# A second buffer for the activation blocks in the key and value projections of a two-sequence transformer layer

**Profile.** One profiled execution on the slowest core, in us unless ns is written; L12 is line 12 of the kernel. 1 busy time (PEld: TensorE's weight loads), 2 busy tenths in 40 slices (PEclk: granted clock), 3 DMA queues, 4 the chain that ended last, 5 costly groups with the idle time before them and its releaser, 6 DMA issues.

```text
span 2765.6 us, 30096 instructions; the slowest of 8 cores (2757.3 to 2765.6 us)
## 1 busy us (share of the span) xinstructions
PE 2109.6 (76%) x10176; PEld 712.4 (26%) x10176; DVE 835.0 (30%) x1369; ACT 1245.1 (45%) x1441; POOL 20.1 (1%) x27
## 2 busy tenths in 40 slices
PE   0027888788978897889667978888888888888835
PEld 0013322222322232223223323222322232223212
DVE  0002300240435043405362205033233323332355
ACT  0000077457446744665300365737563756475511
POOL 0000000000000000000000000000000000000000
PEclk9998998889989898989778999889988998889867
DMA  9971300000320032002212103000130013001201
GB/s 174 206 183 31 86 7 1 31 1 1 96 102 1 15 100 84 1 31 92 77 16 31 61 31 107 31 31 1 61 107 31 1 62 107 31 1 62 92 30 61
DMA packets 85135, 157.23 MB, mean 57 GB/s; under 512 B 1984, under 2 KB 16384, under 8 KB 84992
## 3 DMA queue, kind: packets, MB, share of 16 engines
q1 hardware_dynamic: 53264, 107.07, 11.8%
q0 software_dynamic: 23024, 31.47, 7.6%
q10 hardware_dynamic: 8704, 16.78, 1.6%
HBM read 155.31 MB, written 31.46 MB: 68 GB/s over the span
## 4 chain that ended last, share of the span: by engine, by line
PE 54%; ACT 18%; DVE 11%; DMA 9%; issue 7%; ACTq 1%; DVEq 0%; POOL 0%; SPq 0%; POOLq 0%
PE psg L99 28%; ACT pb L109 12%; PE pspv L99 10%; PE psden L99 10%; ACT lta L109 4%; DMA ws<-wts 3%; PE psa L99 3%; PE psb L99 3%; DMA wsc<-ws 3%; DMA aba<-xT 2%; DVE xka L118 2%; DVE stv L118 2%; DVE rg L118 1%; DVE xra L118 1%; DVE recb L118 1%
## 5 line engine op out<-in xcount | busy, mean ns | idle before, releaser
L109 ACT ACTIVATE pb<-psa 128x1024 bf16<-128x1024 f32 x512 | 522.8, 1021 | 422.4 <-PE psa L99 420.9
L109 ACT ACTIVATE pb<-psb 128x1024 bf16<-128x1024 f32 x512 | 523.8, 1023 | 367.4 <-PE psden L99 195.6
L99 PE MATMUL pspv<-pb,vtb 128*64 128x512 bf16 x2048 | 429.5, 427 | 22.5 <-DVE aba L118 22.4
L99 PE MATMUL psden<-pb,cstb 128*32 128x512 bf16 x2048 | 411.8, 410 | 0.0
L99 PE MATMUL psg<-aba,ws 128*128 128x512 bf16 x632 | 166.9, 421 | 242.1 <-DMA ws<-wsc 189.4
L99 PE MATMUL psg<-xra,ws 128*128 128x512 bf16 x1320 | 348.8, 417 | 0.3 <-issue 0.3
L99 PE MATMUL psa<-qtb,ktb 64*128 64x512 bf16 x1024 | 215.3, 406 | 144.7 <-ACT pb L109 84.6
L118 DVE TENSOR_TENSOR aba<-pspv,rsb 128x512 bf16<-128x512 f32 x64 | 44.3, 692 | 764.0 <-ACT rsb L109 763.0
L99 PE MATMUL psb<-qtb,ktb 64*128 64x512 bf16 x1024 | 207.7, 400 | 61.8 <-ACT pb L109 61.8
L99 PEld LDWEIGHTS pspv<-pb,vtb 128*64 128x64 bf16 x2048 | 110.9, 109 | 285.9 <-issue 285.9
L99 PEld LDWEIGHTS psg<-xra,ws 128*128 128x128 bf16 x1320 | 127.2, 104 | 196.1 <-issue 88.1
(11 more groups left out here) (100 smaller groups left out, 1591.8 us busy)
## 6 DMA issues: line engine op xcount, KB each, us to landing
ws<-wsc SPq DMA_DIRECT2D x36, 2048.0 KB, 9.4
ws<-wts POOLq DMA_DIRECT2D x8, 2048.0 KB, 24.6
y<-xT SPq DMA_DIRECT2D x8, 2048.0 KB, 11.4
outT<-outb ACTq DMA_DIRECT2D x32, 512.0 KB, 3.8
wsc<-ws SPq DMA_DIRECT2D x7, 2048.0 KB, 14.7
aba<-xT POOLq DMA_DIRECT2D x8, 1024.0 KB, 8.8
xra<-xT POOLq DMA_DIRECT2D x6, 1024.0 KB, 10.9
cstf<-cst SPq DMA_DIRECT2D x1, 96.0 KB, 2.3
```

Source lines behind the costliest of these rows:

```text
L99: i = e.matmul(_o, _l, _r, start=_st, stop=_sp, tile_position=_tp, skip_group_check=True)
L109: i = e.activation(_o, _i, _f, scale=_s, bias=_b)
```

**Timings so far.**

| quantity | value |
|---|---|
| time, median of 2 runs | 2766.49 us (2765.75 to 2767.23) |
| profiled execution: time, and span of its slowest core | 2767.39 us, 2765.6 us |
| spans of the 8 cores | 2757.3 to 2765.6 us |
| TensorE busy | 2109.6 us, 76% of the span |
| ScalarE busy | 1245.1 us, 45% |
| VectorE busy | 835.0 us, 30% |
| mean granted TensorE clock of the slowest core | 0.888 of full speed |
| TensorE's waits that a load of `aba` ended | 71.0 us, 7 times |
| of these before 400 us / between 1300 and 1700 us | 29.1 us, 3 times / 41.9 us, 4 times |
| TensorE's first wait, for the weights | 189.4 us |

**Computes.**

```python
# x: [16, 2048, 1024]; 16 heads of 64
q = jnp.einsum('bsm,hmd->bhsd', x, kernel[0])
k = jnp.einsum('bsm,hmd->bhsd', x, kernel[1])
v = jnp.einsum('bsm,hmd->bhsd', x, kernel[2])
scores = jnp.einsum('bhsd,bhtd->bhst', q, k) * scale
attn = jax.nn.softmax(scores, axis=-1)
out = jnp.einsum('bhst,bhtd->bhsd', attn, v)
...
x = _layernorm(x + out @ WO[0])
# feed-forward with token shift, sigmoid gate and squared ReLU
x = _layernorm(x + sigmoid(xr @ W_r.T) * (square(relu(xk @ W_k.T)) @ W_v.T))
```

**Modification.** The blocks alternate between `aba` (1 and 3) and `rg` (2 and 0). A load is put into the GpSimd queue after the K groups of the block before it rather than ahead of its own, and it waits for the load before it and for the last reader of its own tile. For the first use of `rg` that reader is whatever TensorE has been given by then, the sums of the layer norm among it. Block 0 ends up in `rg`, so the first attention tile reads its Q source from there.

```diff
-                for tb in (1, 2, 3, 0):
-                    wait("g", c_g, xb_free[0])
-                    nxb = dma("g",
-                              bass.AP(ABA, 0, [[NCH * QT, 128], [QT, 8], [1, QT]]),
-                              bass.AP(xT, seq * D * S + tb * QT,
-                                      [[S, 128], [128 * S, 8], [1, QT]]), c_xb)
+                order = (1, 2, 3, 0)
+                dsts = {1: ABA, 2: RG, 3: ABA, 0: RG}
+                buf_free = {id(ABA): (c_g, xb_free[0]), id(RG): None}
+                loads = {}
+
+                def emit_load(tb):
+                    buf = dsts[tb]
+                    wait("g", c_xb, c_xb.n)
+                    fa = buf_free[id(buf)]
+                    if fa is not None:
+                        wait("g", fa[0], fa[1])
+                    loads[tb] = dma(
+                        "g",
+                        bass.AP(buf, 0, [[NCH * QT, 128], [QT, 8], [1, QT]]),
+                        bass.AP(xT, seq * D * S + tb * QT,
+                                [[S, 128], [128 * S, 8], [1, QT]]), c_xb)
+
+                emit_load(1)
+                for idx, tb in enumerate(order):
+                    buf = dsts[tb]
+                    nxb = loads[tb]
                     if tb == 0:
                         kv_nxb0[0] = nxb
                     wait("t", c_xb, nxb)
-                    xbch = [ABA[:, k * QT:(k + 1) * QT] for k in range(8)]
+                    xbch = [buf[:, k * QT:(k + 1) * QT] for k in range(8)]
                     for hp in range(NHP):
 ...
                     if kv_fillers:
                         kv_fillers.pop(0)()
+                    if idx + 1 < len(order):
+                        if buf_free[id(RG)] is None:
+                            buf_free[id(RG)] = (c_g, c_g.n)
+                        emit_load(order[idx + 1])
                     for tt in range(4):
 ...
                     if kv_fillers:
                         kv_fillers.pop(0)()
+                    buf_free[id(buf)] = (c_g, wv_last)
                     xb_free[0] = wv_last
 ...
             def q_group(t, oc, qev, u):
-                xsrc = ABA if t == 0 else XRA
+                xsrc = RG if t == 0 else XRA
```

**Forecast.** TensorE was taken to set the pace in the K and V stage, idle during reloads; savings of 35.8 and 22.8 us, 58.6 us together, less a stated 1 us or so for shifts, gave 2708 us, range 2700 to 2721 us.

**Effect.** The kernel now needs 1.8% less time.

The kernel with the change takes 2713.35 us (median of 11 runs, 2708.63 to 2817.04), the kernel before, run beside it, 2768.02 us (10 runs). The ratio is 0.9824, with a 95% interval of 0.9782 to 0.9866: faster by 1.8%, and the interval reaches to both sides of 2%. The profiled execution takes 2706.83 us instead of 2767.39 us.

What follows compares the result with a forecast made beforehand.

Steps and rivals of the forecast that it cites:

- The sum for the first sequence: K and V stage, first sequence: three reload waits of 29.1 us and their restarts of 6.7 us go, 35.8 us.
- The step it rested on: Loads issued once the previous block's K groups are done: 64 V matmuls, about 14.5 us, outlast a load's 8.8 us.
- The restarts: Slow first 16 matmuls behind each reload wait: 6.7 us in the first sequence, about 4.5 us in the second.
- The sum for the second sequence: K and V stage, second sequence: two reloads give back 9.08 and 9.20 us idle and about 4.5 us restarts, 22.8 us.
- its exception: Reload of block 2, second sequence: gives nothing, since TensorE then waited 13.47 us more for VectorE.
- the one wait for VectorE: Second sequence, after block 2's first four K groups: the 13.47 us wait only gets longer with an earlier start.
- The way in which it could have ended slower: TensorE at half clock beyond about 60 us unpaused: some 50 us and 25 us lost, about 2783 us; slower chance 0.02.
- The chance of 0.66: Whole kernel: chance of faster by over 2% (55.3 us); within 2% had 0.32, slower by over 2% 0.02.
- about 1 us off for shifts elsewhere: Outside the K and V waits: about 1 us said to be taken off the 58.6 us gain.

**Why the prediction was right.**

**The main cause.** TensorE no longer stands still while a block of x is reloaded. With the second buffer the five reloads that it alone waited for end before their blocks are needed, and the two stretches of K and V fall from 150.74 to 115.22 us and from 167.79 to 144.72 us, as medians over the cores. That is 58.6 us, and in the slowest core's span of 2765.6 us the stretches outside them changed by 0.5 us together. (A stretch runs from the first K matmul of a sequence to its first score matmul.)

**The sum for the first sequence held.** Forecast were three waits of 29.1 us in all and 6.7 us of slow restarts (the first 16 matmuls behind a wait took longer than 16 in full flow), 35.8 us. The stretch became 35.5 us shorter, and with the change in that sequence alone 35.0 us. The step it rested on was that a load goes out when the K groups of the block before are done and lands within the 64 V matmuls that follow. That is what happened to block 2: its load went out 13.1 us ahead of use and landed in 9.6 us (the 64 V matmuls last 13.8 us from start to start; the forecast's 14.5 us counts overlaps twice). For blocks 3 and 0 the forecast had the time too late: their loads went out 26.9 us ahead, before those K groups had run, because the GpSimd queue waits only for their tile and for the load before. The gain is the same, since either lead is longer than the 9.1 and 9.2 us that these loads took.

**The restarts were rightly a term of their own.** With the one tile kept and the waits filled with matmuls that nobody needs, the 16 matmuls behind a wait took 3.6 us instead of 5.3 to 6.4 us, and the stretches were 12.0 us shorter together; forecast were 11.2 us for the five restarts. The Trainium skill, page "TensorE: Matmul & The Clock Gate", Part 1, says that an idle array falls back to half its clock and gets the full clock only once it is busy again; the traces agree, with a granted clock of 1.00 from 218 to 236 us where the wait is filled and of 0.50 from 224 to 232 us in the kernel before.

**The sum for the second sequence held, with its exception.** Forecast were two reloads, 22.8 us, and nothing for the reload of block 2, because VectorE ends last there. The stretch became 23.1 us shorter, and 22.8 us with the change in that sequence alone. With the load of block 2 put back to its late place TensorE waited 7.37 us for it, and the stretch still took 144.78 us against 144.72 us: that reload was worth 0.1 us, less than the cores differ. One word of the forecast was too simple. It said that the one wait for VectorE, behind the fourth K group (a group is eight matmuls into one PSUM bank), would get longer. It became two waits: the fourth K group now finds its bank still held by the layer norm, which reads the mean from it (6.85 us), and the fifth waits for the copies of K that queue behind the token mix (14.68 us, before 13.47 us).

**The way in which it could have ended slower did not come.** That was half the clock once TensorE has run for about 60 us without a pause, at 2783 us. Here are the windows of the kernel after (us, busy time and instruction count of PE, PEld, DVE, ACT and POOL, granted clock, DMA share, GB/s), one for each block of the first sequence:

```profile
192.00:219.00 27.00, 27.00 (x123) 12.15 (x122) 10.38 (x15) 0.00 (x0) 0.87 (x1) 1.00 0.29 55
219.00:247.00 28.00, 28.00 (x132) 12.69 (x130) 11.07 (x16) 0.00 (x0) 0.87 (x1) 1.00 0.24 38
247.00:274.00 27.00, 27.00 (x127) 12.26 (x126) 11.07 (x16) 0.00 (x0) 1.75 (x2) 1.00 0.51 78
274.00:302.00 28.00, 28.00 (x132) 12.66 (x130) 11.07 (x16) 0.00 (x0) 0.00 (x0) 1.00 0.23 75
```

TensorE was busy for 110 us without a gap at a granted clock of 1.00, which is the higher of its two levels, 2.4 GHz. So no such limit showed on this core, and the other seven were granted 1.00 from 200 to 290 us as well. A smaller fall, to 0.81, appeared on two cores of another run (last section).

**Where it was less sure than it looked.** 2708 us were forecast and 2713.35 us measured, inside the range of 2700 to 2721 us. The chance of 0.66 for more than 2% is neither borne out nor refuted: 1.8% was measured, with an interval of 1.3% to 2.2%. The forecast gain of 58.5 us (2766.49 less 2708) lay only 3.2 us above the mark of 2%, and the times of repeated runs spread by more than that. The forecast also said that it took about 1 us off for shifts elsewhere, but 2766.49 less the full sum of 58.6 us is already 2708 us; the 1 us is not in it. That the sum of 58.6 us is just what the stretches lost is in part luck: it was read on one core, whose two stretches differ from the medians over the cores by 0.4 and 1.9 us.

**What to carry to other kernels.**

Price a removed transfer wait where it stands: its idle time and the slow restart behind it, if TensorE itself ends last there, and nothing if another engine would hold it up a moment later. Here five of six such waits paid 58.6 us and the sixth 0.1 us, although all six end on a load of `aba` and last 7.3 to 10.0 us. A tile that rests during the stage (here the feed-forward part's) can be the second buffer, provided that its last reader is counted into the wait of the first load; the Trainium skill, page "Trainium Kernel Development and Optimization", Best Practices, has "Double-buffer for performance" as a rule, and this case bears it out for the waits that TensorE stood in alone.

**What the runs showed of the hardware that was not expected.**

- Matmuls whose result nobody reads made the one-buffer kernel faster: 210 of them, 42 in each of five waits, cut the stretches of K and V by 12.0 us and the time by a ratio of 0.9948 (0.9917 to 0.998), because the work behind the waits began at full clock.
- On all eight cores at once TensorE was granted 1.00 from 200 to 290 us, busy for at least 89.5 of these 90 us. The Trainium skill, page "TensorE: Matmul & The Clock Gate", Part 1, advises to budget 1.95 GHz for sustained dense matmuls on all cores on the default power profile. This profile shows more. A clock of that size occurs too: with block 2 of the second sequence loaded late, cores 0 and 1 were granted 0.81 (1.94 GHz of 2.4) from 240 us on and 16 matmuls took 4.38 us there, while cores 2 to 7 were granted 1.00 from 200 to 290 us. What decides between the two, no run here shows.
- Loads beside busy engines were not slower: in the first sequence those into `rg` landed in 9.3 us and the one into `aba` in 9.2 us while TensorE and VectorE worked (medians from 200 to 300 us), against 9.1 us for the reloads before, when both stood still.
